# The chunked memory stage of an eight-stage model: sixteen chunks as a loop on the engines, or written out in one block

### Which function is being tuned?

```python
def _L1_attn_ref(out, W_write, W_read, decay, log_alpha):
    gamma = sigmoid(decay)
    v = out @ W_write.T
    wk = out shifted by one token        # a zero row comes first
    rk = out
    # in chunks: r, w, vv are a chunk's rows of rk, wk, v; W is 128x128 and starts at 0
    inter = (W r) * gamma ** p
    S = r w^T
    intra = (S * M) vv                   # M: powers of gamma by lag, causal
    W = gamma ** C * W + (vv * gamma ** (C - 1 - p))^T w
    reads = inter + intra
    return out + exp(log_alpha) * (reads @ W_read.T)
```

### Which lines change?

The loop is replaced by one block that is unrolled in the source over the 16 chunks, with semaphores that count up instead of being set to zero. The copies to `wt` and `rt` are gone; `hp` is read in place by PE and DVE. The SBUF tiles that pass between engines are there twice and alternate by chunk; `p_v` and `p_s` are there twice in PSUM, and each of the eight PSUM tiles now lies in a bank of its own. `memory` is read from one of its two tiles and written to the other. On PE the first three products of chunk i+1 are put ahead of the state and read products of chunk i, and the output product of chunk i-1 behind them. ACT now makes `v`, and DVE makes `vg` from `v` in SBUF instead of from PSUM. DVE mixes chunk i-2 into `x` in chunk i.

```diff
@@ -973,9 +973,14 @@
         decays, from_start, to_end = lag_decay[:, 0:P], lag_decay[:, P:2 * P], lag_decay[:, 2 * P:2 * P + 1]
         chunk_decay = powers[:, 7:8]
         alpha, alpha_inv = st.sb("alpha", P, 1), st.sb("alpha_inv", P, 1)
-        memory = st.sb("memory", P, P)
-        rt, wt, wtok, v, vg, rg, sc, reads, tmp = [st.sb(n, P, P) for n in "rt wt wtok v vg rg sc reads tmp".split()]
-        p_v, p_wt, p_s, p_r, p_m, p_o = [st.ps(f"p_{n}", P, P) for n in "v wt s r m o".split()]
+
+        memory, wtok, v, vg, rg, sc, reads = [[st.sb(f"{n}{b}", P, P) for b in range(2)]
+                                              for n in "memory wtok v vg rg sc reads".split()]
+        tmp = [st.sb(f"tmp{b}", P, P) for b in range(2)]
+        p_v, p_s = [[st.ps(f"p_{n}{b}", P, CH)[:, 0:P] for b in range(2)] for n in "vs"]
+        p_wt, p_r, p_m, p_o = [st.ps(f"p_{n}", P, CH)[:, 0:P] for n in "wt r m o".split()]
+        now = lambda i: hp[:, i * P:(i + 1) * P]
+        later = lambda i: hp[:, i * P + 1:(i + 1) * P + 1]
         gamma_made, step = st.sem("gamma_made"), st.sem("step")
         with nc.Block() as block:
             @block.scalar
...
@@ -989,7 +994,7 @@
-                nc.vector.memset(memory[:], 0.0)
+                nc.vector.memset(memory[0][:], 0.0)
...
@@ -1004,60 +1009,107 @@
-        taken, projected, v_read, turned_read, scored, weighed, r_scaled, read_done, reads_copied, mem_done, out_done, mixed = [
-            st.sem(n) for n in ("taken projected v_read turned_read scored weighed r_scaled read_done reads_copied "
-                                "mem_done out_done mixed").split()]
-        with nc.Fori(0, NT) as i:
-            tok = bass.ds(i * P, P)
-            with nc.Block() as block:
-                @block.tensor
-                def _(pe):
...
+        (projected, scored, turned, v_copied, turned_read, weighed, v_scaled, r_scaled, read_done, reads_copied, mem_done,
+         updated, out_done, mixed, added) = [st.sem(n) for n in (
+             "projected scored turned v_copied turned_read weighed v_scaled r_scaled read_done reads_copied mem_done "
+             "updated out_done mixed added").split()]
+        with nc.Block() as block:
+            @block.tensor
+            def _(pe):
+                def project(i):
+                    b = i % 2
+                    if i >= 2:
+                        pe.wait_ge(weighed, i - 1)
+                        pe.wait_ge(v_copied, i - 1)
+                    nc.tensor.matmul(p_v[b][:], later(i), w_write, start=True, stop=True).then_inc(projected, 1)
+                    nc.tensor.matmul(p_s[b][:], now(i), later(i), start=True, stop=True).then_inc(scored, 1)
+                    if i:
+                        pe.wait_ge(turned_read, i)
+                    nc.tensor.transpose(p_wt[:], now(i), c.ident).then_inc(turned, 1)
+
+                def read_out(i):
+                    pe.wait_ge(reads_copied, i + 1)
+                    if i:
+                        pe.wait_ge(mixed, i)
+                    nc.tensor.matmul(p_o[:], w_read, reads[i % 2][:], start=True, stop=True).then_inc(out_done, 1)
+
+                project(0)
+                for i in range(NT):
+                    b = i % 2
+                    if i + 1 < NT:
+                        project(i + 1)
+                    pe.wait_ge(turned_read, i + 1)
+                    pe.wait_ge(v_scaled, i + 1)
+                    if i:
+                        pe.wait_ge(updated, i)
+                    nc.tensor.matmul(p_m[:], wtok[b][:], vg[b][:], start=True, stop=True).then_inc(mem_done, 1)
+                    pe.wait_ge(r_scaled, i + 1)
+                    if i:
+                        pe.wait_ge(reads_copied, i)
+                    nc.tensor.matmul(p_r[:], memory[b][:], rg[b][:], start=True, stop=False)
+                    pe.wait_ge(weighed, i + 1)
+                    pe.wait_ge(v_copied, i + 1)
+                    nc.tensor.matmul(p_r[:], v[b][:], sc[b][:], start=False, stop=True).then_inc(read_done, 1)
+                    if i:
+                        read_out(i - 1)
+                read_out(NT - 1)
+
+            @block.scalar
+            def _(act):
+                def copies(i):
+                    b = i % 2
+                    act.wait_ge(projected, i + 1)
+                    if i >= 2:
+                        act.wait_ge(read_done, i - 1)
+                        act.wait_ge(v_scaled, i - 1)
+                    nc.scalar.activation(v[b][:], p_v[b][:], ACT.Copy).then_inc(v_copied, 1)
+                    act.wait_ge(turned, i + 1)
+                    if i >= 2:
+                        act.wait_ge(mem_done, i - 1)
+                    nc.scalar.activation(wtok[b][:], p_wt[:], ACT.Copy).then_inc(turned_read, 1)
+
+                copies(0)
+                for i in range(NT):
+                    if i + 1 < NT:
+                        copies(i + 1)
+                    act.wait_ge(read_done, i + 1)
+                    if i >= 2:
+                        act.wait_ge(out_done, i - 1)
+                    nc.scalar.activation(reads[i % 2][:], p_r[:], ACT.Copy).then_inc(reads_copied, 1)
+
+            @block.vector
+            def _(dve):
+                def mix(i):
+                    dve.wait_ge(out_done, i + 1)
+                    if i >= 2:
+                        dve.wait_ge(added, i - 1)
+                    nc.vector.scalar_tensor_tensor(out=tmp[i % 2][:], in0=p_o[:], scalar=alpha[:], in1=later(i),
+                    dve.wait_ge(mixed, i + 1)
+                    tok = slice(i * P, (i + 1) * P)
+                    nc.vector.scalar_tensor_tensor(out=x[:, tok], in0=tmp[i % 2][:], scalar=gate, in1=x[:, tok],
+                                                   op0=ALU.mult, op1=ALU.add).then_inc(added, 1)
+
+                for i in range(NT):
+                    b = i % 2
+                    if i >= 2:
+                        dve.wait_ge(read_done, i - 1)
+                    nc.vector.tensor_tensor(rg[b][:], later(i), from_start, ALU.mult).then_inc(r_scaled, 1)
+                    dve.wait_ge(scored, i + 1)
+                    nc.vector.tensor_tensor(sc[b][:], p_s[b][:], decays, ALU.mult).then_inc(weighed, 1)
+                    dve.wait_ge(v_copied, i + 1)
+                    if i >= 2:
+                        dve.wait_ge(mem_done, i - 1)
+                    nc.vector.tensor_scalar(vg[b][:], v[b][:], to_end, None, ALU.mult).then_inc(v_scaled, 1)
+                    if i >= 2:
+                        mix(i - 2)
+                    if i:
+                        dve.wait_ge(read_done, i)
+                    dve.wait_ge(mem_done, i + 1)
+                    nc.vector.scalar_tensor_tensor(out=memory[1 - b][:], in0=memory[b][:], scalar=chunk_decay, in1=p_m[:],
+                                                   op0=ALU.mult, op1=ALU.add).then_inc(updated, 1)
+                mix(NT - 2)
+                mix(NT - 1)
```

### What did one profiled run look like?

The page is one execution under the profiler, slowest core; times in us unless marked ns, Lnnn a source line. Parts: engine busy times, 40 slices in busy tenths (PEclk is TensorE's granted clock), DMA queues, the critical chain, the costliest instruction groups (busy, mean ns, idle before and its releaser), DMA issues. The chain is left out here.

```text
span 9898.1 us, 146027 instructions
## 1 busy us (share of the span) xinstructions
PE 8393.6 (85%) x27182; PEld 4519.9 (46%) x27182; DVE 7765.6 (78%) x50227; ACT 5790.9 (59%) x36367; POOL 0.2 (0%) x4
## 2 busy tenths in 40 slices
PE   6879599636888888888888888888888888888887
PEld 5763344323444444444444444444444444444442
DVE  4543444558888888888888888888888888888884
ACT  2113155315666666666666666666666666666661
POOL 0000000000000000000000000000000000000000
PEclk8769699768999999999999999999999999999997
DMA  0000000000000000000000000000000000000000
GB/s 26 0 17 0 3 13 13 3 2 30 18 18 18 27 18 18 18 18 18 25 20 18 18 18 18 18 27 18 18 18 18 18 19 25 18 18 18 18 10 12
DMA packets 22069, 165.21 MB, mean 17 GB/s; under 512 B 5742, under 2 KB 10134, under 8 KB 12246
## 3 DMA queue, kind: packets, MB, share of 16 engines
q1 hardware_dynamic: 17803, 152.03, 4.0%
q10 hardware_dynamic: 3403, 4.59, 0.1%
HBM read 154.50 MB, written 2.11 MB: 16 GB/s over the span
## 5 line engine op out<-in xcount | busy, mean ns | idle before, releaser
L1869 PE MATMUL scan_carr<-top_constants 128*128 128x512 f32 x12288 | 5779.4, 606 | 0.0
L1869 PEld LDWEIGHTS scan_carr<-top_constants 128*128 128x128 f32 x12288 | 2179.1, 191 | 1959.4 <-issue 1959.4
L1865 PE MATMUL scan_carr<-scan_hist,top_constants 128*128 128x32 f32 x4096 | 836.8, 287 | 793.2 <-DVE scan_hist L2009 793.2
L1862 PEld LDWEIGHTS scan_carr<-top_constants 128*128 128x128 f32 x4096 | 778.4, 190 | 1048.7 <-issue 1048.7
L1865 PEld LDWEIGHTS scan_carr<-scan_hist,top_constants 128*128 128x128 f32 x4096 | 609.2, 188 | 1020.3 <-DVE scan_hist L2009 1020.3
L1910 ACT ACTIVATE scan_in_act<-scan_to_act 128x16 f32<-128x16 f32 x2048 | 344.1, 168 | 992.3 <-DVE scan_to_act L1978 992.3
L2009 DVE SCALAR_TENSOR_TENSOR scan_hist<-scan_rec,scan_ug 128x32 f32<-128x32 f32 x2048 | 394.2, 192 | 450.3 <-ACT scan_rec L1922 366.2
L1897 ACT ACTIVATE scan_to_dve<-scan_to_act 128x16 f32<-128x16 f32 x2048 | 344.1, 168 | 682.5 <-DVE scan_to_act L1963 682.5
L1862 PE MATMUL scan_carr<-top_constants 128*128 128x32 f32 x4096 | 623.6, 234 | 69.4 <-PEq L54 69.4
L1963 DVE TENSOR_TENSOR_SCAN scan_to_act<-scan_power 128x48 f32<-128x48 f32 x2048 | 547.5, 267 | 102.2
L1976 DVE TENSOR_TENSOR scan_pairs<-scan_to_dve,scan_units 128x32 f32<-128x32 f32 x4096 | 577.7, 183 | 0.0
(11 more groups left out here) (628 smaller groups left out, 13825.3 us busy)
## 6 DMA issues: line engine op xcount, KB each, us to landing
scan_rows<-recurrence_rows SPq DMA_DIRECT2D x64, 2048.0 KB, 7.2
l_packed<-in_L_attn SPq DMA_DIRECT2D x8, 774.5 KB, 4.3
top_constants<-in_constants SPq DMA_DIRECT2D x1, 2239.0 KB, 11.4
l0f_w<-in_L_ffn_W SPq DMA_DIRECT2D x1, 2048.0 KB
l0f_w<-in_L_ffn_W ACTq DMA_DIRECT2D x1, 2048.0 KB
mod_w<-in_L_wmod SPq DMA_DIRECT2D x4, 384.0 KB, 4.7
l0a_w_in<-in_L_attn_W_in SPq DMA_DIRECT2D x1, 1160.0 KB, 5.6
top_x<-in_x ACTq DMA_DIRECT2D x1, 1024.0 KB, 10.3
```

What stands on the lines that cost most here:

```text
L1862: nc.tensor.matmul(carr[s % 2][:, 0:32], c.mean, c.eps32, start=True, stop=False)
L1865: nc.tensor.matmul(carr[s % 2][:, 0:32], c.mean, hist[b][:, r].rearrange("p c n -> p (c n)"), start=False, stop=True).then_inc(carrier, 1)
L1869: nc.tensor.matmul(carr[(s + 1) % 2][:], c.mean, c.square, start=True, stop=True)
```

### How long did it take before?

| | |
|---|---|
| time, median of 3 runs | 9890.75 us (9889.07 to 9893.27) |
| profiled execution, its own time | 9899.94 us |
| span of the profiled execution | 9898.1 us |
| granted TensorE clock over the span | 0.945 of full |
| busy over the span | PE 8393.6 us, DVE 7765.6 us, ACT 5790.9 us |
| the scan's costliest line (L1869) | 12,288 matmuls, 5779.4 us busy |
| the memory stage's DVE operations from 1052 to 1157 us, mean of one | rg 293 ns, sc 291 ns, v 292 ns, vg 342 ns, memory 348 ns, tmp 352 ns, x 352 ns |
| its ACT operations there, mean of one | wt 309 ns, wtok 277 ns, reads 277 ns |

### What did the forecast say?

Latency, not an engine, was taken to bound the memory stage. 16 chunks at 2.4 us (38 us) plus 5 us make 43 instead of 103; with 1 us in the norm, 61 us go: 9830 us, between 9821 and 9844.

### Did it help?

Change in run time: -0.71%.

The changed kernel takes 9822.5 us, median of three runs (9809.6 to 9823.85), against 9890.75 before: a ratio of 0.9929, with a 95% interval of 0.9915 to 0.9942, so it is faster by 0.6 to 0.85%. The profiled execution took 9823.85 us.

A forecast was written before the change was run, and what follows sets the result against it.

The forecast's parts named there:

- Where the time is saved: Memory stage, first copy to last add: the change acts only there, on 102.8 us or 6.4 us a pass.
- The wait of some 2 us: Memory stage, end of each loop pass: about 5 us of serial operations, then some 2 us waiting at the barrier.
- A chunk at 2.4 us: Overlapped memory stage: 2.4 us a chunk, between 2.1 and 2.8, set by the busier engine; 16 chunks are 38 us.
- The loop through the carried memory at about 2.1 us: Memory stage: update, rg, sc, vg and state product, with both mixing operations in their shadow, take about 2.1 us a chunk.
- Filling and draining at 5 us: Ends of the memory stage's pipeline: filling and draining add 5 us to the 38 us of 16 chunks.
- A warmer PE in the following norm, about 1 us: Norm after the memory stage: it starts with a warmer PE, worth about 1 us.
- The rival: the scan's code loads worse: Scan: moved code loads 0.05 us worse in each of 2,048 steps, 100 us back, about 9930 us; chance of slower 0.01.
- The total: Whole kernel: 61 us go, leaving 9830 us, between 9821 and 9844; chance of faster 0.96.

### Why was the prediction right in kind and too cautious in size?

**The main cause.** The memory stage went from 102.8 to 29.7 us, from 6.53 to 1.61 us a chunk. Two things of about equal size make most of it: no barrier stands between chunks any more (24 us), and the work of neighbouring chunks overlaps (25 us, with doubled tiles, a new order and one operation less on DVE). PE's clock, which rose from mostly half to full, adds some 16 us and the input copies 5. A row of kernels between the two takes it apart, with the stage's length read from each trace.
- With the loop only written out, and each chunk still waiting for the one before, the stage took 69.7 us, 33.1 less. From the start of a chunk's last add to the next chunk's first copy were 2.01 us and are 0.38 or 0.39, which makes 24 us in 15 gaps. Some 6 us are a PE clock that rose now and then, and 2 us operations that follow each other sooner.
- With the input slices also read in place it took 54.3 us. 5 of those 15 us are the copies, 10 the clock.
- With chunks overlapping as the data allow, on single tiles and in the loop's order, it took 46.9 us, 7.4 less.
- The rest of the change took off the last 17.2 us: doubled tiles, products put ahead, one operation moved from DVE to ACT, PSUM tiles in banks of their own. The sum is shown; how it divides among them is not.

At the full clock the chunks of these kernels take 3.68, 3.33, 2.84 and 1.61 us. The loop at the full clock would take 5.44 a pass, an estimate from the kernel with products added on PE (3.43 us of work to the last add) and the 2.01 us behind it. What raised the clock in each step was not isolated.

**Where the time is saved.** The prediction put the whole effect between the first copy and the last add, where each pass ran one operation after another and then waited at a barrier. That was right. The wait of some 2 us was 2.01 us from the start of the last add, and the barrier and loop are 1.62 of them. A further 1 us came behind the stage, where the sixteenth barrier had stood: from the end of the last add to the next norm's first operation it took 1.8 us instead of 2.9.

**A chunk at 2.4 us.** This is the step that failed: the prediction took a chunk of the overlapped kernel at 2.4 us, between 2.1 and 2.8, and it takes 1.61. Both of its terms were too large.
- PE was taken between 2.8 us (13 passes at the low clock) and 1.5 us (at the full one). The low level held for the first 3.6 us only; the granted clock was 0.72 from 1048 to 1052 us and 1.00 from 1052 on, and 13 passes took 1.45 us (six pairs whose starts are 0.22 us apart, and one). Ahead of the rise PE had been busy for 3.55 of 3.60 us. In the loop of before it paused about 2.9 us in each pass (first row below) and was mostly at 0.50, which is 1.2 GHz. By the Trainium skill (TensorE: Matmul & The Clock Gate, Part 1) the clock is gated to 1.2 or 2.4 GHz by how busy PE has lately been. The traces agree: 0.50 in the first 3.6 us of this stage, 1.00 behind them. The 1.5 us were in part luck, as they came from a row of another kind of matmul (one output column each, 0.113 us a pass), and the passes here happened to take 0.11 too.
- DVE was taken as the sum of its operations' durations, 2.0 us, and a wait. Durations overlap: rg, sc and vg last 0.28 us each and start 0.20 us apart, an update of 0.35 us is followed after 0.26. The six starts need 1.50 us, as the kernel with vg moved to the front shows. The profile of before had it already: the copy of `p_v` at 1088.20 us lasts 0.29 us and the next operation starts at 1088.41. By the Trainium skill (VectorE: DVE Perf Modes, "The DRAIN you can't avoid") an operation waits until the pipeline ahead of it is empty, but one that is not held (the page's word for one that must wait) starts earlier. The traces show the second case, with 0.20 us behind an operation of 0.28.

```profile
1086.94 0.79 PE L1016 MATMUL mem_p_s<-mem_rt,mem_wt 128*128 128x128 f32 x2 [2.94 <-DVE mem_rt L1041]
...
1088.20 0.29 DVE L1047 COPY mem_v<-mem_p_v 128x128 f32<-128x128 f32 x1
1088.41 0.34 DVE L1048 TENSOR_SCALAR mem_vg<-mem_p_v,mem_lag_decay 128x128 f32<-128x128 f32 x1
```

**The loop through the carried memory at about 2.1 us.** The prediction named a loop of update, rg, sc, vg and state product, as long as DVE's work. It exists and was the limit, at 1.61 us: 0.66 from the update to vg, 0.38 to the state product, 0.57 to the next update. With vg moved ahead of rg and sc, nothing else changed, the period fell to 1.50. It was mis-sized for the same two reasons. Only the update carries the memory on; vg is in the loop because DVE runs it behind the update.

**Filling and draining at 5 us.** The first and last chunks were to add this much. They added 29.7 - 16 x 1.61 = 3.9 us.

**A warmer PE in the following norm, about 1 us.** From its first weight load to its first variance product it took 5.07 us against 5.39, so 0.3 us: the granted clock was 0.50 again for its first 1.2 us, after a pause of 2.6 us on PE. With the 1 us behind the stage this place gave 1.3 us, near the forecast but mostly from the missing barrier.

**The rival: the scan's code loads worse.** The prediction feared 0.05 us more for each of the scan's 2,048 steps, if the chunks' longer code moved it. It did not come: the scan took 7356.3 us in the trace, and 7362.0 before. The 5.7 us less are no effect of the change either, as the kernel with vg moved to the front has the same scan behind the same unrolled code and took 7362.1.

**The total.** 9830 us were forecast, between 9821 and 9844; 9822.5 is at the low edge. That it is inside is in part luck: the stage took 13 us less than the 43 forecast, and 13 us off the total would have been outside. 61 us were expected off, 68.3 came by the medians and 76 between the two traces. Not all of the stage's gain stands in the medians, because the rest of the kernel, which the change does not touch, differs from run to run: in the traces the part between the memory stage and the scan varies by 6 us (it was longest in the changed kernel, 1136.0 us against 1129.6 before) and the part behind the scan by 13. Beside nine later runs of the kernel before (median 9895.14) the same changed times would be 72.6 us less. Why those parts scatter was not looked into.

### What carries over to other kernels?

Where a loop on the engines ends in a barrier, compare the stretch from the last operation to the next pass's first with the pass: here 2.0 of 6.5 us. For a pipelined block take DVE's cost from the starts of neighbouring operations in a dense stretch and PE's from a stretch at the clock that an unbroken stream gets, not from durations in the latency-bound version. Then look for the loop that ties one chunk to the next, through the carried value, a single tile or an engine's order, and put its operations first on their engine: here this brought 1.61 us down to 1.50.

### What did the runs show that was not expected?

- Two strictly serial chains that differ by 0.35 us of copies a chunk had different clocks. With the copies PE swung between 0.50 and 1.00; without them it stayed at 1.00 through the stage after its first 4 us, with PE busy for 34.07 of the 52 us from 1052 to 1104.
- A wait of a DVE operation on the one just before it (the add to x waits for tmp) sets the starts 0.38 us apart, where 0.26 us are enough between two such operations with no wait of that kind.
- Products added to fill PE's pause raised the clock to 0.78 on average and made the stage 4 us longer, as the barrier then waited for them.
